# Value projections ahead of the first shift, the first maxima in three other banks, and a second group in two sets of head pairs

## What was changed

It does three things. All six value projections are emitted ahead of the first shift (before, the last two came at units 2 and 4). The maxima 0 to 17 rotate over banks 5, 6, 2, and 18 to 23 over 3, 6, 2, so the first ones need neither bank 2 nor bank 3, which the last key and value projections of the set-up use. The second group gets two sets of two windows, so a value step there holds units i and i + 6. With it goes a new order of the small work on all engines: key parts, Newton steps (`step`), value copies, key DMAs and warming products (`idle`).

```diff
--- before.py
+++ after.py
@@ -51,7 +51,7 @@
 NPROB = 10
 UNITS = GROUPS * KT
 MAXIMA = GROUPS * HW * NC
-HALVED = 1
+HALVED = 2
 HU = KT // 2
 
 SETS = [(g, HW * (g % 2) + 2 * k, 2, KT * g + k * HU) for g in range(HALVED) for k in range(2)]
@@ -62,9 +62,10 @@
 FIRST = 2 * NC + 2
 LEAD = 2
 SECOND = (14, 18)
-MAXIMA_5 = HW * NC
-MAXIMA_6 = 2 * MAXIMA_5
+MAXIMA_5 = 3 * HW * NC // 2
+MAXIMA_6 = 2 * HW * NC
 COPY_AT = 2
+VALUES_AT = {3: 2}
 TAIL = 12
 HV = NF * H + E
 
@@ -91,16 +92,16 @@
 R_AT, R_W = columns(("blocks", NF * Q // 2), ("one", Q), ("router_b", E), ("expert_b2", H))
 
 
-BESIDE = sorted([(2 * c, 0, "v1_", c) for c in range(1, NC)] + [(7, 1, "yc", 0)]
+BESIDE = sorted([(7, 1, "yc", 0)]
                 + [(SETS[k][3] - LEAD, 4, "m", k) for k in range(1, len(SETS))]
                 + [(KT * g + KT + after, stage, name, g) for g in range(GROUPS)
                    for after, stage, name in ((5, 2, "sum"), (9, 5, "y"))])
 
 
 TURNS = (["Wqk", "bT"] + [f"cT{b}_{c}" for c in range(NC) for b in range(B)] + ["rT0", "ss", "kvc", "wc0"]
-         + ["k0_0", "k0_1", "rT1", "k0_2", "wc1", "k1_0", "k1_1", "v1_0", "m0"]
+         + ["k0_0", "rT1", "k0_1", "k0_2", "wc1", "k1_0", "k1_1", "v1_0", "v1_1", "m0"]
          + ["yc" if name == "yc" else f"{name}{k}" for _, _, name, k in BESIDE])
-APART = {"k1_2": 2, "v0_0": 5, "v0_1": 6, "v0_2": 3}
+APART = {"k1_2": 2, "v0_0": 5, "v0_1": 6, "v0_2": 3, "v1_2": 3}
 
 
 def beside(n):
@@ -115,7 +116,9 @@
 
 def maxima_bank(n):
 
-    ring = (2, 3, 5, 6) if n < MAXIMA_5 else (2, 3, 6) if n < MAXIMA_6 else (2, 3)
+    if n < MAXIMA_5:
+        return (5, 6, 2)[n % 3]
+    ring = (3, 6, 2) if n < MAXIMA_6 else (3, 2)
     return ring[n % len(ring)]
 
 
@@ -303,10 +306,14 @@
                     sp.dma_start(kst[b][slot:SLOTS:len(K_PART), lo:hi, 0:S],
                                  kpc[b][16 * lo:16 * hi, part, :]).then_inc(sem(f"k_copied{b}_{half}"), 16)
 
-            for b in range(B):
-                for half in range(2):
-                    for part in range(3):
-                        copy_keys(b, half, part)
+            for half in range(2):
+                for part in range(3):
+                    copy_keys(0, half, part)
+            for half in range(2):
+                for part in range(2):
+                    copy_keys(1, half, part)
+            for half in range(2):
+                copy_keys(1, half, 2)
             for b in range(B):
                 sp.wait_ge(*been_read(f"y{2 * b + 1}"))
                 sp.dma_start(out[:, b * T:b * T + T], yT[:, b * T:b * T + T]).then_inc(sem("stored"), 16)
@@ -346,15 +353,17 @@
                 at = slice(c * CH, (c + 1) * CH)
                 pool.wait_ge(sem(f"k{b}_whole"), c + 1)
                 pool.wait_ge(sem(f"kpart{b}_0"), c + 1)
-                g.tensor_tensor(kr[b][:, at], kr[b][:, at], kpc[b][:, 0, at], ALU.subtract).then_inc(sem(f"k{b}_rest"), 1)
-
-            for c in range(NC):
-                rest(1, c)
-                if c:
-                    third_part(1, c - 1)
-            third_part(1, NC - 1)
+                g.tensor_tensor(kr[b][:, at], kr[b][:, at], kpc[b][:, 0, at], ALU.subtract).then_inc(rest_of(b, c)[0], 1)
+
             pool.wait_ge(sem("loaded_G"), 16)
             g.tensor_copy(selS[:, :].rearrange("k (w x) -> k w x", x=VW), pg[:, G_AT["sums"]].unsqueeze(2).broadcast_to((128, HW, VW))).then_inc(sem("selS_ready"), 1)
+            rest(1, 0)
+            rest(1, 1)
+            third_part(1, 0)
+            rest(1, 2)
+            pool.wait_ge(sem("nm_ready"), 1)
+            third_part(1, 1)
+            third_part(1, 2)
             pool.wait_ge(sem("x1_ready"), 1)
             pool.wait_ge(*been_read("yc"))
             for b in range(B):
@@ -375,8 +384,8 @@
 
             def layer_norm_var(n):
 
+                mm(bank[3][0:Q, 0:1], small["eps"].broadcast_to((128, Q)), small["mean"], start=True, stop=False)
                 pe.wait_ge(sem("sq_ready"), n + 1)
-                mm(bank[3][0:Q, 0:1], small["eps"].broadcast_to((128, Q)), small["mean"], start=True, stop=False)
                 mm(bank[3][0:Q, 0:1], sq[n][:, :], small["mean"], start=False, stop=True).then_inc(sem("var_ready"), 1)
 
             def layer_norm_spread(n):
@@ -535,6 +544,7 @@
             pe.wait_ge(sem("eT_ready"), 1)
             pe.wait_ge(sem("loaded_D1"), 16)
             mm(evt, pd[:, D_AT["Wv"]], eT[:, :], start=True, stop=True).then_inc(sem("evt_full"), 1)
+            deviations(1)
             anchors(3)
             keys(0, 1)
             pe.wait_ge(sem("evt_ready"), 1)
@@ -549,7 +559,6 @@
                 last = mm(bank[2][:, e * Q:(e + 1) * Q], lw[:, e:e + 1].broadcast_to((Q, 128)), ident[0:Q, 0:Q], start=True, stop=True)
             last.then_inc(sem("lwB_ready"), 1)
             tr(lwt, lw[:, :], ident[0:Q, 0:Q]).then_inc(sem("lwt_full"), 1)
-            deviations(1)
             pe.wait_ge(sem("loaded_E"), 16)
             pe.wait_ge(sem("hs_ready"), 1)
             mm(bank[4][:, 0:Q], gw2, hs[:, NF - 1, :], start=True, stop=True).then_inc(sem("gate_ready"), 1)
@@ -569,15 +578,15 @@
 
             pe.wait_ge(sem("x1_ready"), 1)
             mm(bank[2][:, 0:Q], center, x1T[:, :], start=True, stop=True).then_inc(sem("xc_ready"), 1)
-            idle(2)
+            idle(1)
             layer_norm_var(1)
             pe.wait_ge(sem("xs_ready"), B)
             mm(bank[7][:, 0:Q], Wq1, xs[:, :], start=True, stop=True).then_inc(sem("qraw_full"), 1)
             value_projection(0, 0)
+            value_projection(0, 1)
+            layer_norm_spread(1)
             keys(1, 0)
-            layer_norm_spread(1)
-            value_projection(0, 1)
-            keys(1, 1)
+            value_projection(0, 2)
 
             for c in range(2):
                 pe.wait_ge(*been_read(f"v0_{c}"))
@@ -589,8 +598,9 @@
                               start=(part == 0), stop=(part == 2))
                 if w % 2:
                     last.then_inc(sem("qs_ready"), 1)
+            keys(1, 1)
             keys(1, 2)
-            value_projection(0, 2)
+            value_projection(1, 0)
 
 
             def maxima(n):
@@ -606,10 +616,12 @@
                 if maxima_bank(n) == 6:
                     pe.wait_ge(sem("qblk_ready1"), 1)
                 if n == 0:
-                    pe.wait_ge(*been_read("k1_2"))
-                    pe.wait_ge(*been_read("v0_2"))
                     pe.wait_ge(sem("ones_loaded"), 16 * B)
                     pe.wait_ge(sem("kst_padded"), B)
+                if n == 2:
+                    pe.wait_ge(*been_read("k1_2"))
+                if n == MAXIMA_5:
+                    pe.wait_ge(*been_read("v1_2"))
                 before = [k for k in range(n) if maxima_bank(k) == maxima_bank(n)]
                 if before:
                     pe.wait_ge(sem("a_free"), before[-1] + 1)
@@ -662,7 +674,7 @@
                     if g >= 2:
                         pe.wait_ge(sem("acc_copied"), g - 1)
                     else:
-                        pe.wait_ge(sem("a_free"), (MAXIMA_5, MAXIMA_6)[g])
+                        pe.wait_ge(sem("a_free"), 1 + max(n for n in range(MAXIMA) if maxima_bank(n) == 5 + g))
                 pe.wait_ge(sem("exp_done"), units[-1] + 1)
                 products = sorted((t, w, j, n) for n in units for t, w, j in in_unit(n)[2])
                 for t, w, j, n in products:
@@ -698,12 +710,17 @@
 
             for k in range(FIRST):
                 if k == FIRST - 1:
-                    value_projection(1, 0)
-                    pe.wait_ge(sem("qblk_ready3"), 1)
-                    idle(2)
+                    pe.wait_ge(*been_read("v0_2"))
+                    value_projection(1, 2)
+                    idle(1)
                     spread_maxima(0)
                 maxima(k)
-            stages = {"v1_": lambda c: value_projection(1, c), "yc": lambda _: shift_projection(),
+                if k == 1:
+                    value_projection(1, 1)
+                    pe.wait_ge(sem("qblk_ready3"), 1)
+                if 2 < k < FIRST - 1:
+                    idle(1)
+            stages = {"yc": lambda _: shift_projection(),
                       "m": spread_maxima, "sum": sums, "y": project}
             for n in range(UNITS + TAIL):
                 for k in maxima_at(n):
@@ -794,6 +811,7 @@
             run(P0T[:, TPC * c:TPC * c + TPC, :].rearrange("p t q -> p (t q)"), s0[c][0:KP, 0:TPC * 128], ACT.Copy).then_inc(sem(f"p0T_ready{c}"), 1)
             act.wait_ge(sem("evt_full"), 1)
             run(evT[:, :], evt, ACT.Copy).then_inc(sem("evt_ready"), 1)
+            copy_deviations(1)
             first_part(0, 0)
 
             act.wait_ge(sem("lmx_ready"), 1)
@@ -806,28 +824,28 @@
 
             act.wait_ge(sem("lwt_full"), 1)
             run(lwT[:, :], lwt, ACT.Copy, scale=2.0).then_inc(sem("lwT_ready"), 1)
-            copy_deviations(1)
             first_part(0, 1)
-            second_part(0, 0)
             act.wait_ge(sem("gate_ready"), 1)
```

(27 more changed lines are left out.)

## The computation

```python
xq = _ada_ln(x1, cond, Wss_q, bss_q)          # 56 rows a batch
xkv = _ada_ln(ctx, cond, Wss_kv, bss_kv)      # 1500 rows a batch
q = (xq @ Wq + bq).reshape(B, 56, 16, 8)
k, v = split((xkv @ Wkv + bkv).reshape(B, 1500, 2, 16, 8))
scores = einsum('bqhd,bkhd->bhqk', q, k) / sqrt(8)
attn = softmax(scores)
out = x1 + einsum('bhqk,bkhd->bqhd', attn, v).reshape(B, 56, 128) @ Wp + bp
```

## Baseline

| what | us |
|---|---|
| median of 3 runs | 105.71 (105.65 to 105.94) |
| the profiled execution | 105.88 |
| its span on the slowest core (4) | 104.0 |
| spans of the 8 cores | 103.1 to 104.0 |
| TensorE / VectorE / ScalarE / GpSimd busy | 90.5 / 69.9 / 58.3 / 13.5 |

### Profiler output for the unedited kernel

One profiled execution on the slowest core, in us unless ns is written; L12 is line 12 of the kernel. 1 busy time (PEld: TensorE's weight loads), 2 busy tenths in 40 slices (PEclk: granted clock), 3 DMA queues, 4 the chain that ended last, 5 costly groups with the idle time before them and its releaser, 6 DMA issues.

```text
span 104.0 us, 2599 instructions; the slowest of 8 cores (103.1 to 104.0 us)
## 1 busy us (share of the span) xinstructions
PE 90.5 (87%) x989; PEld 61.8 (59%) x991; DVE 69.9 (67%) x209; ACT 58.3 (56%) x140; POOL 13.5 (13%) x32
## 2 busy tenths in 40 slices
PE   5998989999999898862999798999869999899831
PEld 2667446997896575541455575666547667567620
DVE  1437984895579598680987989968799789204040
ACT  4225464630254583799635668556455777787510
POOL 7200000002900000028960000300000000000000
PEclk9999999999999999997559999999999999999997
DMA  2899952999300599894499950000000000000000
GB/s 66 152 282 284 288 198 28 270 197 261 96 23 9 180 252 222 215 208 109 120 210 237 214 115 0 0 6 0 6 0 0 0 6 0 17 0 3 6 0 11
DMA packets 4696, 11.16 MB, mean 107 GB/s; under 512 B 1065, under 2 KB 1321, under 8 KB 4684
## 3 DMA queue, kind: packets, MB, share of 16 engines
q1 hardware_dynamic: 4684, 10.99, 41.9%
HBM read 6.31 MB, written 0.07 MB: 61 GB/s over the span
## 4 chain that ended last, share of the span: by engine, by line
PE 64%; DVE 19%; ACT 9%; issue 5%; ACTq 0%; DVEq 0%
PE bank L616 11%; PE bank L670 10%; PE bank L648 7%; PE bank L398 6%; DVE mx L1131 5%; PE bank L441 3%; ACT vs L776 3%; PE bank L433 3%; PE bank L418 3%; PE bank L689 2%; DVE st L918 2%; PE bank L680 2%; PE bank L543 2%; DVE rsum L1149 2%; PE bank L478 2%
## 5 line engine op out<-in xcount | busy, mean ns | idle before, releaser
L1131 DVE TENSOR_REDUCE mx<-bank 112x1 f32<-112x500 f32 x48 | 30.1, 672 | 7.4 <-PE bank L616 7.4
L616 PE MATMUL bank<-kst,qblk 98*128 98x500 bf16 x48 | 18.1, 416 | 5.1 <-ACT vs L776 2.7
L648 PE MATMUL bank<-qblk,kst 98*128 98x112 bf16 x192 | 16.7, 213 | 0.4 <-ACT pf L871 0.2
L648 PEld LDWEIGHTS bank<-qblk,kst 98*128 98x128 bf16 x192 | 13.0, 99 | 6.0 <-ACT qblk L727 0.6
L871 ACT ACTIVATE pd<-bank 125x448 f32<-125x448 f32 x20 | 10.6, 544 | 7.4 <-PE bank L648 7.2
L616 PEld LDWEIGHTS bank<-kst,qblk 98*128 98x128 bf16 x48 | 4.7, 104 | 11.0 <-issue 6.7
L871 ACT ACTIVATE P0T<-bank 125x448 f32<-125x448 f32 x15 | 7.9, 546 | 3.2 <-PE bank L648 3.2
L398 PE MATMUL bank<-warm 128*128 128x512 bf16 x18 | 7.6, 537 | 1.4 <-DVE warm L946 1.2
L1149 DVE RECIPROCAL rsum<-bank 128x112 f32<-128x112 f32 x4 | 3.4, 853 | 7.9 <-PE bank L680 7.9
L776 ACT ACTIVATE vs<-bank,rstd 125x128 f32<-125x128 f32 x24 | 6.8, 370 | 3.3 <-PE bank L441 3.3
L670 PE MATMUL bank<-pd,vs 125*32 125x112 f32 x160 | 7.6, 265 | 0.0
(11 more groups left out here) (201 smaller groups left out, 158.8 us busy)
## 6 DMA issues: line engine op xcount, KB each, us to landing
kst<-kpc SPq DMA_DIRECT2D x24, 187.5 KB, 3.6
rB<-r_scr SPq DMA_DIRECT2D x2, 750.0 KB, 6.8
ctxn<-ctx SPq DMA_DIRECT2D x6, 224.0 KB
pd<-D SPq DMA_DIRECT2D x1, 513.5 KB, 5.0
pe<-E SPq DMA_DIRECT2D x1, 512.0 KB, 9.9
pd<-D SPq DMA_DIRECT2D x1, 449.5 KB, 6.6
pf<-F SPq DMA_DIRECT2D x1, 449.5 KB, 8.0
pc<-C SPq DMA_DIRECT2D x1, 448.0 KB, 7.4
```

The source lines that it names most:

```text
L616: mm(bank[maxima_bank(n)][:, 0:CH], qblk[:, b, w, :], kst[b][:, w, c * CH:(c + 1) * CH], start=True, stop=True).then_inc(sem("a_full"), 1)
L648: last = mm(scB[n % 2][:, j * W2:(j + 1) * W2], kst[b][:, w, t * KP:t * KP + KW], qblk[:, b, w, 0:W2], start=True, stop=True)
L1131: v.tensor_reduce(mx[:, n // NC, n % NC:n % NC + 1], bank[maxima_bank(n)][0:W2, 0:CH], AX.X, ALU.max).then_inc(sem("a_free"), 1)
```

## A guess before measuring

The prediction took ScalarE's list to bound the first scores and VectorE the second group's units without value products. From 105.7 us it took 2.8 gained and 0.8 given back: 103.7 us, 8 times in 10 between 102.3 and 105.1.

## Measured

Change in run time: -1.0%.

The median of nine executions of the changed kernel is 105.03 us (104.45 to 106.79), that of nine executions of the kernel before 106.10 us (105.65 to 106.59): ratio 0.9895, 95% interval 0.9857 to 0.9933, so 1.1 us faster where 2.0 were forecast. Six of the nine executions of the changed kernel are left out of the ratio, because one die ran over 1% longer than the other at a lower clock or the time lay over 1.5% above the fastest; the two medians, over all nine, give 0.990 as well. The time lies just inside the range of 102.3 to 105.1 us, but the kernel before took 0.4 us more here than the 105.71 that the forecast starts from.

What follows compares the result with a forecast made beforehand.

Steps and rivals of the forecast that it cites:

- The step of the first scores: At the start: ScalarE's work up to the copied shift lets the scores start at 53.5 against 55.18, 1.7 us earlier.
- The list of ScalarE's work: Ahead of the shift, from 43.41: q blocks 1.45, nine key copies, two value copies of 1.14, together 9.9 us, to 53.3.
- The step of 2.8 us gained at the first value products: At the first value products, 64.5 before: 2.8 us gained, with two value projections gone and VectorE two reductions further on.
- The step of 0.8 us given back by the split: Second group's twelve units, 13.1 us before: bunched value products give back about 1.3 us, less where VectorE comes ahead; 0.8 taken.
- Both halves of the mechanism: Second group: six units without value products, held by VectorE, take 7.5 us; six more with them, plus an output product, 6.9.
- The net, 2.8 gained less 0.8 given back: Whole kernel: 105.7 - 2.8 + 0.8 = 103.7 us; faster with chance 0.86, slower 0.08.

## Looking back

### Why the prediction was right on the direction and wrong on the size

**What the outcome consists of.** The change gains 3.2 us on a core that keeps TensorE's clock: such cores span 100.2 to 100.5 us where those of the kernel before spanned 103.1 to 104.0. On most cores the granted clock then falls from 2.4 to 1.2 GHz (1.00 to 0.50 in the rows), starting between 56 and 61.5 us and for 3 to 10 us, over the first group's value products. There TensorE is the engine that everything waits for, and a unit costs 1.8 us instead of 1.04. In the execution of 104.88 us that takes back 1.5 us on five of eight cores and 2.7 on the one with the longest fall. The metric is the slowest core, and the slowest core of an execution spans 103.2 us (median of nine) against 104.0 in the profile of the kernel before, so 1.1 us of gain is left. With eighteen warming products (products whose result nobody reads) ahead of that stretch, and nothing else changed, the clock of none of the eight traced cores fell there, and the kernel took 103.06 us, 2.8% under the kernel before instead of 1.1%.

**The step of the first scores, 1.7 us earlier.** They came 3.2 us earlier. The list of ScalarE's work was the right limiter, but its sum was too large: I added the durations that the timeline shows for nine key copies (0.71 and 0.63), and instructions on one engine overlap in those records. The longer copies start 0.60 us apart. Two value copies of 1.14 took 2.15 together, and the q blocks began at 42.79 rather than 43.41. From the q blocks to the copied shift it was 8.8 us, not 9.9. About 0.5 us of the 3.2 may be TensorE's clock, which the changed kernel holds in 48 to 55 us: filling the gap ahead of the first maximum in the kernel before brought its first exponential 0.5 us forward.

**The step of 2.8 us gained at the first value products.** Near: 3.1 us on the mean of the cores (the ninth exponential starts at 61.1 instead of 64.2), so this missed little.

**The step of 0.8 us given back by the split,** which bunches value products in the twelve units of the second group. Both halves of the mechanism are there, and they cancel: units 12 to 20 became 1.2 us shorter and units 20 to 26 1.3 us longer, and with the second group set back to one set those numbers turned round. So nothing is given back there, where 0.8 was forecast. What the split does cost, 0.6 us, lies earlier, in units 0 to 8: the three small operations of one more shift on VectorE and their latencies now stand in the full stretch ahead of unit 8. The split alone, put on the kernel before, lengthened units 0 to 8 by 0.5 us and units 14 to 26 by 0.1, and its median by 1.3 us. That total was not foreseen; part of it comes from executions without a trace.

**The net, 2.8 gained less 0.8 given back.** The step that failed is the one that the sum lacked: it took the granted clock behind 55 us for given, a term of nothing that turned out at 1.5 to 2.7 us. On cores that kept the clock the gain was 3.2 us, more than the 2.0 forecast, because the start brought more and the split took less than the sum had them. The missing term pulls the other way, so that 105.03 us still lies inside the range forecast is in part luck. The clock line of the kernel before showed one fall ahead of the tail, in a stretch where VectorE and ScalarE set the pace. Filling that gap alone brought 0.3%, so that fall was nearly free. The change filled it. But it also took two value projections out of the stretch behind it and put one more shift into VectorE's work there. In the 8 us behind the first exponential TensorE is then busy for 5.84 us, where it was busy for 6.84 in the kernel before, both at full clock, and none of its waits in 50 to 60 us is longer than 0.8 us. The fall moved from a stretch where it cost half a microsecond to one where it costs 1.5 to 2.7. One row for this was in hand, 55 to 60 us of the kernel before, core 4 (length, busy time of PE, PEld, DVE, ACT, POOL, granted clock, DMA share, GB/s):

```profile
55.00:60.00 5.00, 4.07 (x38) 2.77 (x37) 4.72 (x11) 3.18 (x9) 0.00 (x0) 1.00 0.99 227
```

VectorE is busy for 4.72 of 5.00 us there, so a TensorE relieved of two projections of 1.10 us as shown would wait, not run ahead. That the clock can fall behind waits of under 1 us, no row of the kernel before shows.

What "TensorE: Matmul & The Clock Gate" of the Trainium skill says under "What's actually happening" bears on this: the low rate is the default and activity lifts it. By that, added products should help to hold the clock, and the traces agree: busy for 9.67 of 10 us, the clock stayed at 1.00 on all eight cores. At 7.25 of 10 us one core's clock fell (0.64 over 60 to 64 us), and at 7.24 another's stayed at 1.00.

**Open.** Cores with the same instructions up to 60 us part there, so what decides on a single core wasn't found. The moved projections and the split were not separated by time, and the projections were not moved back alone. What the runs do show is that both take work from TensorE in the 8 us behind the first exponential: 6.84 us busy before, 6.19 with everything changed but the split, 5.84 with all of it. Cores with a mean clock under 0.97 over their span are 7 of 40 with one set and 56 of 104 with two (two comparisons), which fits the split doing part of it.

### What to carry to other kernels

Work taken off TensorE in a stretch that another engine paces can bring its clock down, and if TensorE paces the next stretch, that takes back part of the gain: here 1.5 to 2.7 of 3.2 us. Look at TensorE's busy time just ahead of such a stretch, and try to fill it with dead products that end in a bank about to be overwritten; here they cost 0.4 us and brought 1.7% of the time. Read the granted clock per core and not only on the slowest. A spread of spans over cores that do the same work is the sign, and as the slowest of eight cores counts, one long fall is enough. When summing an engine's list from a timeline, use the distance between starts, not the shown durations: copies shown as 0.71 us started 0.60 apart.

### What the runs showed of the hardware that was not expected

Eight cores with the same program got different clocks in the same stretch: in one execution two kept 1.00 through 50 to 70 us and six fell to 0.50, which cost five of them 1.45 us and one 2.7 (41.7 us from the first to the last exponential, against 43.15 and 44.4). The clock fell although TensorE never waited longer than 0.8 us in 50 to 60 us and was busy for over 70% of that time, where the fall of the kernel before followed an idle stretch of 2.67 us. "TensorE: Matmul & The Clock Gate" of the Trainium skill says, under "What's actually happening", that the gate keeps its own time, which doesn't start with the kernel, so that the point where the rate changes varies; the spread over cores agrees with that. Only the two levels 0.50 and 1.00 are seen in pure stretches; the values between them are stretches that hold both: the core with 0.64 over 60 to 64 us has 1.00 up to 61.1 and 0.50 behind it.
